# A fourth pair of eight products at the start of a two-group matrix kernel, and one pair fewer behind the first group's last seven

### What is the reference?

```python
x = x.reshape(-1, 2 * F)                      # (1024, 10240), F = 5120
x1, x2 = (x[:, :F], x[:, F:])
h1 = leaky_relu(layer_norm(x1 @ W1.T))        # W1 is (256, 5120)
h2 = leaky_relu(layer_norm(x2 @ W1.T))
h1 = leaky_relu(layer_norm(h1 @ W2.T))        # W2 is (64, 256)
h2 = leaky_relu(layer_norm(h2 @ W2.T))
h = jnp.concatenate([h1, h2], axis=-1)
h = leaky_relu(layer_norm(h @ W3.T))          # W3 is (8, 128)
return h @ W4.T                               # W4 is (1, 8)
```

### What does the change do?

The first group's letters become `EHEE` + three times `SEE` + two times `SE` + `SEL`: the fourth unit is now an eight, the first seven is unit 4, and one eight (no longer two) stands between the last seven and L. The hand-written loads of SP gain the new unit, and the W of the first seven (unit 4) is issued ahead of that seven's x. ACT and DVE take the new unit 3 into the first run and treat the shorter crossing run. Apart from that, `variance1` drops a copy: the reciprocal's product now reads the sum where it lies.

```diff
-W23_UNIT = 7
+W23_UNIT = 8
...
-ORDER = ("EHE" + "SEE" * 3 + "SE" * 2 + "SEEL", "F" + "SE" * 8 + "SD")
+ORDER = ("EHEE" + "SEE" * 3 + "SE" * 2 + "SEL", "F" + "SE" * 8 + "SD")
...
             load_halves(UNITS[0], 3)
+            load_w_after(UNITS[1])
             load_seven(0)
             load_two(0)
-            load_w_after(UNITS[1])
             load_halves(UNITS[1], 0)
             load_halves(UNITS[1], 1)
-            load_seven(1)
-            load_two(1)
             load_w_after(UNITS[2])
             load_halves(UNITS[2], 0)
             load_halves(UNITS[2], 1)
+            load_seven(1)
+            load_two(1)
+            load_w_after(UNITS[3])
+            load_halves(UNITS[3], 0)
+            load_halves(UNITS[3], 1)
...
                 if crosses(es):
                     copy_p1(es[0].g)
-                    start_w(es[2])
-                    for k in range(2):
-                        for u in es[1:3]:
-                            hi(u, u.parts[k])
                     g = es[0].g
-                    hi(es[3], es[3].parts[0])
+                    for part in es[1].parts:
+                        hi(es[1], part)
+                    hi(es[2], es[2].parts[0])
                     leak1(g, 0, 0)
-                    hi(es[3], es[3].parts[1])
+                    hi(es[2], es[2].parts[1])
                     leak1(g, 0, 1)
...
                     if i == 0:
                         hi(es[2], es[2].parts[0])
+                        start_w(es[3])
                         hi(es[2], es[2].parts[1])
                         start_w(n)
                     hi(n, n.parts[0])
-                    for j, u in enumerate(es[1:] if i else [], 1):
+                    for j, u in enumerate(es[1:] if i else es[3:], 1):
...
-                    if i == 0 or len(es) == 1:
+                    if len(es) == 1:
                         end_w(n)
                         hi(n, n.parts[1])
...
             def variance1(n, a, b, summed):
                 dve.wait_ge(var1_summed, n)
-                dve.reciprocal(var1_inverse[:, a * J:b * J], summed)
-                dve.tensor_copy(var1[:, a * J:b * J], summed).then_inc(var1_copied, 1)
-                dve.wait_ge(var1_copied, n)
-                cancel(a, b)
+                step(dve.reciprocal(var1_inverse[:, a * J:b * J], summed))
+                cancel(a, b, summed)
...
                 if crosses(es):
                     seven_into(g, 0)
+                    lo(es[1], es[1].parts[0])
                     seven_into(g, 1)
-                    w_lo(es[2])
-                    lo(es[1], es[1].parts[0])
+                    lo(es[1], es[1].parts[1])
                     seven_into(g, 2)
                     seven_into(g, 3)
                     lo(es[2], es[2].parts[0])
-                    lo(es[1], es[1].parts[1])
-                    lo(es[2], es[2].parts[1])
-                    lo(es[3], es[3].parts[0])
                     for m in range(M):
                         eight_into(g, 0, m)
-                    lo(es[3], es[3].parts[1])
+                    lo(es[2], es[2].parts[1])
...
                     lo(es[2], es[2].parts[0])
+                    w_lo(es[3])
                     lo(es[2], es[2].parts[1])
                     sums(n)
+                    lo(es[3], es[3].parts[0])
                     lo(n, n.parts[0])
+                    lo(es[3], es[3].parts[1])
```

More of the change, by code:

```diff
@@ L284, in rec_kernel @@
         h3_summed = sem("h3_summed")
-        var1_copied = sem("var1_copied")
         cancelled_ready = sem("cancelled_ready")
@@ L852, in variance1, with cancel @@
                 dve.wait_ge(var1_summed, n)
-                dve.reciprocal(var1_inverse[:, a * J:b * J], summed)
-                dve.tensor_copy(var1[:, a * J:b * J], summed).then_inc(var1_copied, 1)
-                dve.wait_ge(var1_copied, n)
-                cancel(a, b)
-            def cancel(a, b):
-                dve.tensor_tensor(cancelled[:, a * J:b * J], var1_inverse[:, a * J:b * J], var1[:, a * J:b * J], ALU.mult)\
+                step(dve.reciprocal(var1_inverse[:, a * J:b * J], summed))
+                cancel(a, b, summed)
+            def cancel(a, b, summed):
+                dve.tensor_tensor(cancelled[:, a * J:b * J], var1_inverse[:, a * J:b * J], summed, ALU.mult)\
                     .then_inc(cancelled_ready, 1)
@@ L879, in variance1_of_first_columns @@
                 step(dve.reciprocal(var1_inverse[:, 0:J], var1[:, 0:J]))
-                cancel(0, 1)
+                cancel(0, 1, var1[:, 0:J])
             def variance2(n, a, b, summed):
@@ L1009, in _ @@
                     step(dve.reciprocal(var1_inverse[:], var1[:]))
-                    cancel(0, B)
+                    cancel(0, B, var1[:])
                     dve.wait_ge(small_copied, 1)
```

### What did one profiled run look like?

The page is one execution under the profiler, slowest core; times in us unless marked ns, Lnnn a source line. Parts: engine busy times, 40 slices in busy tenths (PEclk is TensorE's granted clock), DMA queues, the critical chain, the costliest instruction groups (busy, mean ns, idle before and its releaser), DMA issues.

```text
span 227.8 us, 2907 instructions
## 1 busy us (share of the span) xinstructions
PE 221.7 (97%) x988; PEld 178.6 (78%) x988; DVE 196.3 (86%) x268; ACT 155.1 (68%) x243; POOL 32.4 (14%) x44
## 2 busy tenths in 40 slices
PE   8999999999999999999999999999999999999991
PEld 3887877888888888888868888888888888888771
DVE  4789999959879999997897999989896999986773
ACT  5997989689498598963886546546555768743540
POOL 0000020200200200000012222233526202000014
PEclk9999999999999999999999999999999999999997
DMA  6999999999999998546749787775899899600000
GB/s 219 399 406 406 401 358 320 308 258 336 313 235 370 303 288 274 198 150 224 273 83 276 207 279 245 227 233 158 266 321 349 185 318 206 186 0 1 3 0 1
DMA packets 19294, 54.56 MB, mean 240 GB/s; under 512 B 2836, under 2 KB 3220, under 8 KB 19280
## 3 DMA queue, kind: packets, MB, share of 16 engines
q1 hardware_dynamic: 16448, 49.65, 61.5%
q0 software_dynamic: 2688, 4.47, 12.3%
q10 hardware_dynamic: 144, 0.26, 0.5%
HBM read 53.58 MB, written 0.01 MB: 235 GB/s over the span
## 4 chain that ended last, share of the span: by engine, by line
PE 82%; DVE 5%; DMA 4%; ACT 4%; issue 1%; POOL 1%; SPq 1%; POOLq 0%; DVEq 0%
PE acc L1051 80%; DMA xe_raw<-x 4%; PE acc L1179 2%; DVE xe_lo L716 2%; ACT xe_hi L601 2%; DVE x_sum L771 1%; ACT xt_hi L601 1%; ACT we_hi L555 1%; DVE x_sum L781 1%; ACT we_hi L561 0%; POOL inv L494 0%; PE acc L1192 0%; ACT stage L561 0%; ACT ws_hi L555 0%; PE acc L1208 0%
## 5 line engine op out<-in xcount | busy, mean ns | idle before, releaser
L1051 PE MATMUL acc<-xe_lo,we_hi 128*128 128x512 f32 x160 | 62.6, 391 | 0.3 <-DVE xe_lo L716 0.2
L1051 PE MATMUL acc<-xe_hi,we_lo 128*128 128x512 f32 x160 | 62.3, 389 | 0.0
L601 ACT CAST xe_hi<-xe_raw 128x1024 fp32r<-128x1024 f32 (+1 forms) x46 | 46.1, 1010 | 23.0 <-PE acc L1051 19.9
L716 DVE TENSOR_TENSOR xe_lo<-xe_raw,xe_hi 128x1024 fp32r<-128x1024 f32 (+1 forms) x46 | 53.2, 1175 | 9.1 <-ACT xe_hi L601 8.9
L1051 PE MATMUL acc<-xe_hi,we_hi 128*128 128x512 f32 x160 | 43.9, 390 | 0.0
L601 ACT CAST xt_hi<-x_sum 128x2048 fp32r<-128x2048 f32 x15 | 28.6, 1909 | 11.9 <-DVE x_sum L787 11.9
L1051 PEld LDWEIGHTS acc<-xe_lo,we_hi 128*128 128x128 f32 x160 | 30.0, 188 | 7.8 <-issue 1.7
L716 DVE TENSOR_TENSOR xt_lo<-x_sum,xt_hi 128x2048 fp32r<-128x2048 f32 x15 | 34.3, 2288 | 1.9 <-ACT xt_hi L601 1.9
L1051 PEld LDWEIGHTS acc<-xe_hi,we_hi 128*128 128x128 f32 x160 | 30.0, 188 | 6.8 <-issue 0.7
L1051 PEld LDWEIGHTS acc<-xe_hi,we_lo 128*128 128x128 f32 x160 | 30.0, 188 | 6.1
L1051 PE MATMUL acc<-xt_hi,ws_lo 128*128 128x512 f32 x68 | 26.5, 389 | 0.0
(11 more groups left out here) (114 smaller groups left out, 297.9 us busy)
## 6 DMA issues: line engine op xcount, KB each, us to landing
xe_raw<-x SPq DMA_DIRECT2D x49, 512.0 KB, 5.2
xs_raw<-x SPq DMA_DIRECT2D x15, 768.0 KB, 5.9
stage<-w SPq DMA_DIRECT2D x22, 256.0 KB, 5.5
x_sum<-x SPq DMA_DIRECT2D x7, 512.0 KB, 4.7
x_sum<-x POOLq DMA_DIRECT2D x7, 512.0 KB, 7.8
x_sum<-x SPq DMA_DIRECT2D x8, 256.0 KB, 4.5
stage<-w SPq DMA_DIRECT2D x2, 128.0 KB, 3.1
xe_raw<-x ACTq DMA_DIRECT2D x1, 256.0 KB, 3.0
```

The costliest lines, as they stand in the source:

```text
L601: act.copy(hi_of(u, part), raw_of(u, part)).then_inc(hi_ready[part.buffer], 1)
L716: dve.tensor_tensor(lo_of(u, part), raw_of(u, part), hi_of(u, part).bitcast(F32), ALU.subtract)\
L1051: return pe.matmul(acc[:, bank, :], w, x, start=first, stop=True, skip_group_check=True)
```

### What were the times without the change?

| | |
|---|---|
| median of 3 runs | 229.59 us (229.48 to 229.81) |
| profiled execution, its own time | 229.57 us |
| span of that execution, first to last instruction | 227.8 us |
| mean granted clock of PE | 0.994 of full speed |
| PE busy | 221.7 us, 97% of the span, 988 matmuls |
| PE loading weights | 178.6 us, 78% |
| DVE busy | 196.3 us, 86% |
| ACT busy | 155.1 us, 68% |

### What happened to the run time?

New time over old: 0.9968, so close to no change.

The changed kernel took **228.8 us** (median of 22 runs, 228.54 to 230.09), the kernel before 229.53 in the same comparison: a ratio of 0.9968, 95% interval 0.9958 to 0.9979, so 0.5 to 1.0 us less. The forecast was 228.6. The way of the change and the place of it were right; the gain was about three quarters of what the sum gave.

What follows compares the result with a forecast made beforehand. Preparation was taken to set the pace up to 37 us, PE after it. From 229.57: -1.20 + 0.20 + 0.08 + 0 - 0.06 = -0.98, so 228.6 us; range 228.2 to 229.2.

Steps and rivals of the forecast that it cites:

- What bounds the kernel: Up to 37 us preparation sets the pace, then PE; 1.20 us of PE lost in old units 3 and 5.
- PE's busy column: Rival: PE idles only 0.33 us in unit 5 of before, so the time is 229.3; chance 0.05.
- ACT's row: In the kernel before, ACT works in one piece from 12.83 us, preparing data for PE.
- Loads: First seven's W, moved ahead of its x, lands at about 14.8, x 0.67 later; 0.5 to 1.5 spare, cost nothing.
- The rival that loads in flight finish together: First seven's W lands at 17.5, unit 3 loses 1.3, 229.8; case of the stall only moving, chance 0.12.
- Unit 3: the term that was mis-sized: New unit 3's second half: its low part reaches PE 0.10 late, put at 0.20 lost; bounds 0 and 0.5.
- The second seven and unit 6: Unit 6, ahead of the second seven: that seven's W lands at 31.6, 0.08 lost; bounds 0 and 3.2.
- The slower outcome: Rival: second seven's W takes up to 9.5 us to land, unit 6 waits, up to 231.8; chance 0.04.
- The crossing: Between the groups, DVE's first `eight_into` slips 0.45, F's bank is just in time; cost nothing, bounds 0 and 0.3.
- `variance1`: At the kernel's end, dropping the copy gains 0.06; bounds 0 and 0.1.
- The signs: Profile after: first seven starts 27.5 to 27.8, second 43.2 to 43.6; ACT waits 1 to 2.5 for second seven's W.
- the three signs of being wrong: Forecast wrong if unit 6 takes over 5.9 us, unit 3 takes over 5.9, or F waits for a bank.

Runs made afterwards that it cites:

- the second half ahead of T: Changed kernel with ACT making the last eight's second-half high part before that of the next seven's T: 227.98 us, and 227.95 in a second take.
- the other profile of the old order: The kernel before with only the `variance1` edit (copy dropped): 229.61 us, ratio 0.9991.
- the place of W: Changed kernel with W of the first seven issued behind that seven's x again: 229.72 us, ratio to before 1.0002.
- The copies on ACT: Changed kernel with three small copies into unused tiles added on ACT between unit 2's halves: 229.42 us, ratio 0.9989.

### Why was the prediction right, and where its size was off?

- **What bounds the kernel.** Right. The 1.20 us were there to be had: with the second half ahead of T, 0.03 of it is lost. PE's busy column did not tell it: if PE had had only 0.33 to give, the change could not have gained 0.70, nor the 0.56 that the other profile of the old order leaves. But 1.20 is what one profile lost, and that other one lost 1.03. The Trainium skill (Perfetto Trace Analysis, section Identifying the Most-Contended Engine) says that matmul busy time is no good measure of how near TensorE is to its limit, and names the busy share of the weight loads as one of two to use instead. The trace agrees: from unit 4 to unit 5 of before the matmuls' share falls from 100% to 95%, that of the weight loads from 83% to 66%. What was lost is read most exactly from the starts.
- **ACT's row.** The prediction read it as one piece from 12.83, and it was not: ACT of before waits 0.31 for a load at 14.18, 1.26 for DVE's `sums` at 19.48 and 0.63 for them at 31.89. The forecast does not hang on that, as it was worked out step by step for the new order.
- **Loads.** Right in what they cost. W of the first seven was issued at 10.38 and landed after 4.5 us, at 14.9 (14.8 forecast), and ACT starts on it without a wait. The rival that loads in flight finish together did not occur: the last piece of that seven's x, issued 0.84 behind W, landed after 6.3 us, at 17.5. The words "moves from behind to ahead of its x" were wrong for the kernel before, as said at the place of W; the new letters would have put it behind, and that costs 0.76.
- **Unit 3: the term that was mis-sized.** It was put at 0.20 and measured 0.40. The step that failed is "nothing moves ahead of 22.05 us": the program does not, but the first loads land differently from run to run, and ACT and PE take different shares of it. The forecast used ACT's start of before, 3.78 ahead of PE's unit 2; the two profiles of the change have 3.58 and 3.60. The 3.78 was the exception: in nine of the twelve profiles PE loses 0.30 to 0.45 in unit 1's first half, and there the distance is 3.56 to 3.61; in the other three, before among them, that half loses nothing and the distance is 3.63 to 3.78. The copies on ACT show that such a difference goes to PE one to one. The place (second half of unit 3, behind T on ACT) was right.
- **The first seven** loses nothing, as forecast; the 0.19 of before is gone.
- **The second seven and unit 6.** 0.08 forecast, 0.08 measured. Its W landed after 4.3 us instead of 5.6, and the point from which it costs lies within a few tenths of the forecast's. The slower outcome did not come, because this load was some 1.5 us (32.3 - 30.8) ahead of that point.
- **The crossing.** Forecast at nothing, with a slip of 0.45 on DVE: the slip was 0.48 (0.14 behind F, 0.34 ahead of it before) and F did not wait, but the second group's first seven did. Its first `lo` matmul of T came 0.24 late (121.69 to 122.84 against 0.91), where before has 0.12 and the kernel with the second half ahead of T 0.13: some 0.11 that the sum lacked. And the slip's cause was not the one given, as told above.
- **`variance1`.** Right, 0.21 instead of 0.27.
- **The signs.** Several came out otherwise: the first seven started at 28.08 (27.5 to 27.8 forecast) and the second at 43.80 (43.2 to 43.6), 0.19 of which is the later start of unit 2; ACT's wait for W of the second seven was 0.91 (1 to 2.5), and unit 3's late half is in no list of waits. None of the three signs of being wrong showed.

Together: 0.72 up to the second seven where 0.92 was forecast, less some 0.06 from there to the third unit of the second group (80.86, where 86.24 less one eight's 5.44 were 80.80: 0.12 lost behind F's start, 0.06 gained ahead of it), plus 0.04 at the end: 0.70. The forecast's gain of 0.98 lies at the edge of the measured interval, 0.5 to 1.0.

### What carries over to other kernels?

Where one engine works in an unbroken row ahead of the bound engine, price a change by that row. Once the slack is used up, what delays the row delays the bound engine one to one (0.38 here gave 0.39, and 0.74 gave 0.76), while up to there it is free (3.4 more of waiting gave 1.73). An item that is due soon should not stand behind a long one that is not. A new order may need a load moved with it: here the order without the load was worth nothing. A lead that one engine has over another in a single profile can be that profile's own; look at a second one before a term of 0.2 is built on it. Read a pipelined engine's losses from start to start, against the pace of an undisturbed stretch.

### What did the runs show of the hardware that was not expected?

The first loads scatter. All that leads up to PE's unit 2 is the same in the twelve profiles, and yet it began between 16.43 and 17.54 us, and ACT had the x of the first eight's second half between 6.52 and 7.80. That spread of 1.1 us is larger than the change's effect, so spans of single profiles mislead here (the second take of the best version, at 17.17, has 228.73 us, hardly under the change's median); counted from unit 2, two takes of one kernel agreed within 0.02 in the new order, and within 0.2 in the old. What makes the first loads scatter is left open.
